# Slots in two halves of a batch, tiles in the order in which they become full, and 12 of 16 output groups summed beside the tiles

### What is the reference?

```python
def attn(x):
    q, k, v = split(x @ W_qkv.T, 3)
    q, k = relu(q) + EPS, relu(k) + EPS
    kv = einsum('bnd,bne->bde', k, v)
    z = 1.0 / (einsum('bnd,bd->bn', q, k.sum(axis=1)) + EPS)
    return einsum('bne,fe->bnf', einsum('bnd,bde,bn->bne', q, kv, z), W_out) + b_out

def ffn(x):                                   # E = 8 experts, K = 2, D = 256, H = 512
    top_vals, top_idx = top_k(x @ router_w.T, 2)
    top_w = softmax(top_vals)
    h = square(relu(einsum('nd,edh->enh', x, w1)))
    y = einsum('enh,ehd->end', h, w2)
    return sum over the 2 chosen experts of top_w * y[expert, row]

x = layernorm(x + attn(x))
out = layernorm(x + ffn(x))
```

### Which lines change?

The slots of a batch are given out in two halves of 2048 rows each, and the tiles are numbered in the order in which their last row can arrive, over both batches; a tile that one batch leaves part-filled is filled on by the next. This makes 141 tiles, not 142, and loads of tiles wait for the scatters of only as many half batches as they can hold rows of (tiles below 24 for the first half of batch 0, below 56 for batch 0, below 88 for the first half of batch 1). The routing on VectorE has more operations for it, in both batches, and the table of the tiles' experts is compared against 24 starts in two operations, not 8 in one. The first 12 groups of output are summed beside the tiles, a new one every 5.5 steps, and 4 are left for after the last tile; their loads are all issued at once, and their results go to a buffer of their own.

```diff
     NG = NT // GT
-    ST = 2 * NT + E - 1
-    NS = B * ST
+    HT = NT // 2
+    NQ = B * 2
+    NS = 2 * B * NT + 2 * E - 3
     NWD = (NS + 7) // 8
+    NSL = NWD * 8
+    SURE = [(q + 1) * 2 * HT - (E - 1) for q in range(NQ)]
+    FULL = {1: 2 * NT + E - 1, 2: 6 * HT + E - 1}
+    KNOWN = FULL[1] // 8 * 8 + 8
+    LATER = 2 * NT
+    OUTS = (NQ - 1) * HT // GT
+    LEFT = HT // GT
...
         PEEL = 24
         COUNT_STEP = 8
-        OUT_ROUND = ST // 8 + 2
-        assert 8 * OUT_ROUND >= ST + 8 and NS // 8 == OUT_ROUND + NT // 4 - 1
+        OUT_AT = [FULL[1] + 3 + 11 * g // 2 for g in range(OUTS)]
+        OUT_FROM = OUT_AT[0] // 8 * 8
+        OUT_END = OUT_AT[-1] + 17
+        assert OUT_AT[NT // GT] >= FULL[2] + 3
...
-            for b in range(B):
-                sp.dma_start(xs_v[:, b * ST:(b + 1) * ST, :],
-                             PADROW[:, :].rearrange("p (o c) -> p o c", o=1).broadcast_to([P, ST, ROW])).then_inc(s_fill[b], 16)
-
-
-            sp.wait_ge(s_scat[0], 16 * 2 * NT)
+            for b, own in enumerate((slice(0, KNOWN), slice(KNOWN, NSL))):
+                sp.dma_start(xs_v[:, own, :],
+                             PADROW[:, :].rearrange("p (o c) -> p o c", o=1).broadcast_to([P, own.stop - own.start, ROW])).then_inc(s_fill[b], 16)
+
+
+            sp.wait_ge(s_scat[0], 16 * 2 * HT)
             sp.wait_ge(u_mm, B * NT)
...
-            with sp.Fori(1, ST // 8) as i:
+            ready = [SURE[q] // 8 for q in range(NQ)]
+            assert ready[0] >= 2
+            with sp.Fori(1, ready[0]) as i:
                 for v in range(4):
                     load_pair(i * 4 + v, v)
-            for q in range(ST // 8 * 4, ST // 2):
-                load_pair(q, q % 4)
-            sp.wait_ge(s_scat[1], 16 * 2 * NT)
+            sp.wait_ge(s_scat[1], 16 * 2 * HT)
+            with sp.Fori(ready[0], ready[1]) as i:
+                for v in range(4):
+                    load_pair(i * 4 + v, v)
+            sp.wait_ge(s_scat[2], 16 * 2 * HT)
...
-            for q in range(ST // 2, OUT_ROUND * 4 + 4):
+            stored = 0
+            for q in range(ready[1] * 4, (NS + 1) // 2):
+                if q == ready[2] * 4:
+                    sp.wait_ge(s_scat[3], 16 * 2 * HT)
                 load_pair(q, q % 4)
-            for g in range(1, NG + 1):
-                for v in range(4):
-                    q = (OUT_ROUND + g) * 4 + v
-                    if q < NS // 2:
-                        load_pair(q, v)
-                    if v == 3 and g >= 2:
-                        store_rows(g - 2)
-            store_rows(NG - 1)
+                if OUT_AT[stored] + 23 <= 2 * q + 1:
+                    store_rows(stored)
+                    stored += 1
+            store_rows(stored)
             for v in range(8):
                 sp.wait_ge(s_y[v], results(NS, v))
             sp.wait_ge(y_mm, NS)
-
-            def store_group(g):
+            for g in range(LEFT):
+                for k in range(2):
+                    sp.dma_start(YW[0][:, g, k, :, :], yr_v[:, k, (OUTS + g) * GT:(OUTS + g + 1) * GT, :]).then_inc(s_yt[g], 16)
+            for g in range(stored + 1, OUTS):
+                store_rows(g)
+            for g in range(LEFT):
                 sp.wait_ge(x1_rdy, (B * NG + g) + 1)
-                sp.dma_start(of[:, NT + g * GT:NT + (g + 1) * GT, :], KS[:, g % 2, :, :]).then_inc(s_ot[g % 2], 16)
-
-            for g in range(NG):
-                if g >= 2:
-                    sp.wait_ge(s_yt[g % 2], 32 * (g // 2))
-                for k in range(2):
-                    sp.dma_start(YW[g // 4][:, g % 4, k, :, :],
-                                 yr_v[:, k, NT + g * GT:NT + (g + 1) * GT, :]).then_inc(s_yt[g % 2], 16)
-                if g >= 3:
-                    store_group(g - 3)
-            for g in range(NG - 3, NG):
-                store_group(g)
+                sp.dma_start(of[:, (OUTS + g) * GT:(OUTS + g + 1) * GT, :], YO[:, g, :, :]).then_inc(s_ot[g % 2], 16)
...
                 nc.gpsimd.indirect_dma_start(
                     out=x_slots, out_offset=bass.IndirectOffsetOnAxis(ap=IDX[:, b, k, t:t + 1], axis=0),
-                    in_=X[:, t + b * NT, :], in_offset=None).then_inc(s_scat[b], 16)
+                    in_=X[:, t + b * NT, :], in_offset=None).then_inc(s_scat[2 * b + t // HT], 16)
...
+            def result(j):
+
+                scatter_result(j, j % 8)
+                for g, at in enumerate(OUT_AT):
+                    for k in range(2):
+                        if j != min(at - 2 + 3 * k, NS - 1):
+                            continue
+                        if k == 0 and g % (NT // GT) == 0:
+                            for v in range(8):
+                                pool.wait_ge(s_y[v], 16 * len(range(v, FULL[1 + g // (NT // GT)], 8)))
+                        add_rows(g, k)
...
+            rounds(PEEL // 8, LATER // 8 - 1)
+            pe.wait_ge(eid_rdy, 2)
+            rounds(LATER // 8 - 1, ROUNDS)
             w = words_of(ROUNDS - 1, 2)
...
             pe.wait_ge(y_ev, NS)
-            for g in range(NG):
+            for g in range(LEFT):
...
+            for s in range(OUT_FROM, OUT_END):
+                if s < NS + 3:
+                    act_step(s, s % 8)
+                for g, at in enumerate(OUT_AT):
+                    if s == at + 10:
+                        out_sqrt(g)
+                    elif s in (at + 15, at + 16):
+                        for t in range(2):
+                            out_apply(g, 2 * (s - at - 15) + t)
...
-                V.tensor_copy(SE[:, :], start_e)
-                then(V.tensor_tensor(CNT[:, :], SI[:, :, NT - 1:NT].rearrange("p e o -> p (e o)"), start_e, ALU.subtract))
+                then(V.tensor_tensor(SEP[:, 0, :], start_e, PREV[:, :], ALU.subtract))
                 V.tensor_tensor(flat(SX[:, :, :]), flat(SX[:, :, :]), PS[:, 0, COUNTS], ALU.add).then_inc(cnt_used, 1)
 
-            def route_slots_a(b):
-
-                then(V.tensor_scalar(CI[:, :], CNT[:, :], float(P - 1), None, ALU.add))
-                then(V.tensor_scalar(CI[:, :], CI[:, :], 7, None, ALU.arith_shift_right))
-                then(V.tensor_copy(NTL[:, :], CI[:, :]))
-                then(V.tensor_tensor_scan(TBI[:, :], ONE[:, 0:1].broadcast_to([P, E]), NTL[:, :], 0.0, ALU.mult, ALU.add))
-                then(V.tensor_tensor(TBX[:, :], TBI[:, :], NTL[:, :], ALU.subtract))
-                then(V.tensor_scalar(PD[:, 0, :], TBX[:, :], float(P), float(b * ST * P), ALU.mult, ALU.add))
-                then(V.tensor_tensor(OFF[:, :], PD[:, 0, :], SE[:, :], ALU.subtract))
+            def over_h(a):
...
+            def over_h(a):
+
+                return bc(a.rearrange("p (h o) e -> p h o e", o=1), [P, 2, HT, E])
+
+            def by_half(a):
+
+                return a.rearrange("p (h t) e -> p h t e", h=2)
+
+            def route_floors(b):
+
+                last = SI[:, :, :].rearrange("p e (h t) -> p h e t", h=2)[:, :, :, HT - 1:HT].rearrange("p h e o -> p h (e o)")
+                then(V.tensor_tensor(CH[:, :, :], last, bc(SEP[:, 0:1, :], [P, 2, E]), ALU.subtract))
+                if b == 0:
+                    V.tensor_copy(PREV[:, :], CH[:, 1, :])
+                    V.tensor_copy(SEP[:, 1, :], SEP[:, 0, :])
+                    then(V.tensor_copy(CHI[:, :, :], CH[:, :, :]))
+                else:
+                    V.tensor_copy(CHI[:, 0, :], CH[:, 0, :])
+                    then(V.tensor_tensor(MM[:, 1, :], CH[:, 0, :], AL[:, 3, :], ALU.max))
+                    then(V.tensor_tensor(MM[:, 2, :], MM[:, 1, :], CH[:, 0, :], ALU.subtract))
+                    V.tensor_tensor(SEP[:, 1, :], SEP[:, 0, :], MM[:, 2, :], ALU.subtract)
+                    then(V.tensor_tensor(CH[:, 1, :], CH[:, 1, :], MM[:, 2, :], ALU.add))
+                    then(V.tensor_scalar(CHI[:, 1, :], CH[:, 1, :], float(P - 1), None, ALU.add))
+                then(V.tensor_scalar(CHI[:, :, :], CHI[:, :, :], 7, 7, ALU.arith_shift_right, ALU.logical_shift_left))
+                then(V.tensor_copy(AL[:, 1:3, :] if b == 0 else FL[:, :, :], CHI[:, :, :]))
+
+            def part_tile(seen, r):
+
+                then(V.tensor_tensor(MM[:, 0, :], seen, AL[:, r, :], ALU.is_gt))
+                then(V.scalar_tensor_tensor(out=AL[:, r + 1, :], in0=MM[:, 0, :], scalar=float(P), in1=AL[:, r, :], op0=ALU.mult, op1=ALU.add))
+
+            def route_places(b):
+
+                if b == 0:
+                    part_tile(CH[:, 1, :], 2)
+                else:
+                    then(V.tensor_tensor(AL[:, 4, :], FL[:, 0, :], AL[:, 3, :], ALU.max))
+                    part_tile(MM[:, 1, :], 4)
+                    then(V.tensor_tensor(AL[:, 6, :], FL[:, 1, :], AL[:, 5, :], ALU.max))
+                r = 3 * b
+                own = slice(r, r + 3)
+
+                def line(a):
+                    return a.rearrange("p r e -> p (r e)")
+
```

(256 more changed lines are left out.)

12 lines of the change are left out of this document (8 added, 4 removed).

### Where does the old version spend its time?

The page is one execution under the profiler, slowest core; times in us unless marked ns, Lnnn a source line. Parts: engine busy times, 40 slices in busy tenths (PEclk is TensorE's granted clock), DMA queues, the critical chain, the costliest instruction groups (busy, mean ns, idle before and its releaser), DMA issues.

```text
span 799.8 us, 20741 instructions
## 1 busy us (share of the span) xinstructions
PE 696.8 (87%) x7111; PEld 623.1 (78%) x7112; DVE 559.9 (70%) x1814; ACT 385.9 (48%) x674; POOL 401.3 (50%) x344
## 2 busy tenths in 40 slices
PE   5999988889589870989999999999999999999473
PEld 4888866668578750979999999999999999998242
DVE  4676846988975696988565665566777777777376
ACT  1135454333211155555555555555666666666144
POOL 0246561433247775225777777754544544554321
PEclk9999999999789996999999999999999999999688
DMA  9960000999112323224444444426556576752784
GB/s 284 362 202 1 1 2 0 295 336 335 36 47 101 107 97 112 87 72 127 130 148 148 139 147 139 145 90 134 130 128 163 145 175 159 170 145 80 237 272 149
DMA packets 92550, 115.46 MB, mean 144 GB/s; under 512 B 7618, under 2 KB 82510, under 8 KB 92496
## 3 DMA queue, kind: packets, MB, share of 16 engines
q1 hardware_dynamic: 71088, 72.56, 30.5%
q0 software_dynamic: 21408, 42.23, 18.3%
HBM read 53.65 MB, written 62.94 MB: 146 GB/s over the span
## 4 chain that ended last, share of the span: by engine, by line
PE 60%; DVE 14%; POOL 12%; issue 6%; DMA 4%; ACT 3%; SPq 0%; ACTq 0%; DVEq 0%; POOLq 0%
PE PS L705 21%; PE PS L721 20%; POOL x_slots L429 10%; PE PS L565 4%; PE PS L593 3%; PE PS L682 3%; PE PS L579 3%; PE PS L547 2%; DMA W<-y_rows 2%; POOL y_rows L436 1%; DVE X L1128 1%; DMA BB<-in_L_attn_b_out_dram 1%; PE PS L793 1%; DVE SG L1036 1%; DVE VAR L1104 1%
## 5 line engine op out<-in xcount | busy, mean ns | idle before, releaser
L436 POOL DMA_INDIRECT y_rows<-Qb,YID x142 | 150.7, 1062 | 169.8 <-ACT Qb L910 155.2
L705 PE MATMUL PS<-Qb,W 128*128 128x128 f16 x3408 | 214.5, 220 | 3.4 <-DVE Qb L1403 1.6
L721 PE MATMUL PS<-W,Qb 128*128 x1704 | 209.1, 273 | 0.7 <-ACT Qb L910 0.7
L705 PEld LDWEIGHTS PS<-Qb,W 128*128 x3408 | 196.4, 98 | 6.0 <-issue 3.8
L721 PEld LDWEIGHTS PS<-W,Qb 128*128 128x128 f16 x1704 | 160.7, 98 | 17.4 <-issue 1.0
L429 POOL DMA_INDIRECT x_slots<-X,IDX x128 | 130.2, 1018 | 57.6 <-issue 38.7
L890 ACT ACTIVATE Qb<-PS 128x512 f32<-128x512 f32 x142 | 85.0, 598 | 136.2 <-PE PS L705 135.0
L1403 DVE COPY Qb<-PS 128x512 f16<-128x512 f16 x142 | 60.4, 425 | 111.3 <-PE PS L682 110.2
L1429 DVE TENSOR_TENSOR Qb<-Qb 128x512 f16<-128x512 f32 x142 | 98.9, 697 | 4.9
L896 ACT ACTIVATE Qb<-Qb 128x512 f32<-128x512 f32 x142 | 89.4, 630 | 4.5
L565 PE MATMUL PS<-WKR,XT 128*128 128x264 f32 x384 | 62.7, 320 | 20.9 <-issue 7.7
(11 more groups left out here) (199 smaller groups left out, 873.3 us busy)
## 6 DMA issues: line engine op xcount, KB each, us to landing
x_slots<-PADROW SPq DMA_DIRECT2D x2, 9230.0 KB, 48.1
Qb<-x_slots SPq DMA_DIRECT2D x71, 260.0 KB
X<-in_L_attn_x_dram SPq DMA_DIRECT2D x16, 512.0 KB, 8.4
W<-y_rows SPq DMA_DIRECT2D x16, 512.0 KB, 5.7
W<-in_L_ffn_w_dram SPq DMA_DIRECT2D x14, 512.0 KB, 8.7
out_dram<-KS SPq DMA_DIRECT2D x12, 512.0 KB, 3.5
STG<-y_rows POOLq DMA_DIRECT2D x8, 512.0 KB, 6.2
KS<-y_rows POOLq DMA_DIRECT2D x8, 512.0 KB, 6.2
```

The lines of the kernel that those rows point to most:

```text
L436: nc.gpsimd.indirect_dma_start(out=y_rows, out_offset=bass.IndirectOffsetOnAxis(ap=YID[:, j % 16, :], axis=0), in_=YS[:, v, :], in_offset= ...
L705: last = nc.tensor.matmul(PS[:, 2 + v % 4, hc * P:(hc + 1) * P], w1_block(w, c, wp, hc), XTF[:, v % 2, (2 * c + xp) * P:(2 * c + xp + 1) * P],
L721: last = nc.tensor.matmul(PS[:, 6 + v % 2, 0:D], HHL[:, v % 2, hp, c * P:(c + 1) * P], w2_block(w, c, wp), start=(n == 0), stop=(n == 3 * ...
```

### What were the times without the change?

| | |
|---|---|
| time, median of 3 runs | 807.67 us (804.98 to 808.2) |
| the profiled execution's own time | 801.54 us |
| its span | 799.8 us, mean granted TensorE clock 0.96 |
| busy share of TensorE, VectorE, ScalarE, GpSimd | 87%, 70%, 48%, 50% |
| chain that ended last, by engine | PE 60%, DVE 14%, POOL 12%, issue 6%, DMA 4%, ACT 3% |
| DMA | 115.46 MB, mean 144 GB/s |

### Faster or slower?

New time over old: 0.9733, so faster.

The changed kernel takes 783.98 us (median of 4 runs, 783.58 to 788.42) against 806.44 us (median of 4): a ratio of 0.9733, with a 95% interval from 0.969 to 0.9776, so by the ratio 21.5 us less, with 18 to 25 as bounds.

What follows compares the result with a forecast made beforehand. TensorE was taken to bound the tile stage, groups run one behind another the end, and VectorE's work the start. Sum: -2.9 - 19 - 7 + 9 = -20 us, from 807.67 to 788 us, range 777 to 799.

Steps and rivals of the forecast that it cites:

- The end: After the last tile: groups run one behind another at 4.8 us each, so four fewer take off 19 us.
- The groups that move: Beside the tiles: four more groups, one in 5.5 steps, put VectorE at 80 to 85%; TensorE should keep its pace.
- The feared 0.5 us in each step: Tile stage: VectorE or its DMA waits hold TensorE up in 70 steps, 35 us back, 823 us; slower was given 0.06.
- The start: Before and at the first tiles: early load gives 7 us, 5 us more VectorE work stands against it, 2 us net.
- the 7 us that the early load frees: Before the first tile's copy: VectorE is idle for 6.94 us, so an earlier load gives 7 us at most.
- one tile fewer: Tile stage: TensorE sets the pace at 2.88 us a tile, so one tile fewer takes 2.9 us off.
- The 4 us: First steps of the tile stage, where VectorE is full: 4 us lost to the longer routing and wider tables.

### Why the forecast of 788 us was right

The forecast was 20 us less, 788 us with 777 to 799 as range; the measured time is 783.98 us. The main cause is the number of output groups after the last tile: with the last four groups of the kernel before left out and nothing else changed, it took 784.93 us in place of 806.83, and the new order with 8 groups still at the end took 802.67 us, ratio 0.9966 (0.9928 to 1.0005), no gain clear of the noise. Step by step, with intervals between the same events of the traces:

- **The end: four groups fewer were to take off 19 us.** Right, and a little too small: from the last result transfer to the end it is 59.5 us before and 38.0 after, 21.5 us for four groups or 5.4 each. The forecast took the mean of seven intervals, 4.8 us. But the groups are not alike. Cut to four groups, the kernel before scales them (783.20 - 771.10) / 3 = 4.0 us apart, with their loads issued early. In the whole kernel before the fourth is scaled by 776.02 us and the eighth by 796.38, 5.1 us apart, and a second load of result rows, 6.34 us long, stands on the chain of waits at 763.83 us. The groups that go away were the dear ones, which the mean hides.
- **The groups that move were to cost TensorE nothing beside the tiles, with VectorE at 80 to 85%.** Right in the main. VectorE came to 78.23 of 95 us (82%) with TensorE at 94.38 of 95. With the four moved groups left out altogether the kernel took 782.5 us, 1.5 us less by the medians. In the trace the cost shows in one place, the end of TensorE's loop over the tiles: two steps take 9.51 us there and 6.23 without the groups, 3.3 us. The feared 0.5 us in each step did not come: in the steps between loop ends late in the stage TensorE ran on at 2.88 us a tile.
- **The start was to give back only 2 us, as VectorE's routing eats 5 of the 7 us that the early load frees.** Right: from the start of the giving out of slots to the first product it is 104.0 us before and 102.2 after. VectorE reaches the end of the attention's work 5.3 us later after that start (101.8 in place of 96.5 us), and its 6.94 us of idle time before the first tile are used up to the last. The split in halves is what keeps the start from growing: with one wait more, for all scatters of batch 0, that interval was 108.4 us and the time 788.82 us.
- **In the tile stage one tile fewer was to take 2.9 us off, and the routing of batch 1 to cost 4 in the first steps.** The net was mis-sized: 1 us more was forecast for the stage, 3.4 was measured (420.0 to 423.4 us from the first product to the last result transfer). The 4 us were estimated from no row. In the changed kernel's trace the loss is 3.3 us at the loop's end, as above, 1.4 in the first two steps (5.87 us in place of 4.43, at a mean granted clock of 0.69 in place of 0.87 from 320 to 330 us) and 1.0 in short waits on VectorE between 360 and 400 us (0.24 + 0.47 + 0.94 us in place of one of 0.65). The 2.9 us of the tile stand against it. The figure holds to some 1.4 us, by which the stage differed between the kernel before and the same kernel cut to four groups at the end (420.0 and 421.4 us), alike up to there.

That the traces give 19.9 us from the giving out of slots on, just as the forecast had added up, is in part luck: the end gained 2.5 us more than forecast and the stage lost 2.3 us more. The range did not need this luck.

The routing's passes can be priced one by one: in batch 0 a pass over 128x256 takes 0.42 us (0.61 for the one that reads a transposed array), one over 128x8 0.17, and the table's compare went from 0.74 us (128x568) to 1.35 (128x1152) and 0.75 (128x576). The Trainium skill, "VectorE: DVE Perf Modes", section "The TRN2 errata — SBUF-src ops pay a fixed extra latency per instruction", gives (N + 151) / 0.96 ns for a float32 addition of two tensors of N columns. By that estimate it is 0.424 us at 256, 0.166 at 8 and 1.357 at 1152, and the trace agrees with each to 0.01 us. A pass over 8 columns thus costs two fifths of one over 256, and the longer routing pays for the number of its passes beside their size.

### What carries over to other kernels?

Price what leaves the end of a program by the pieces that leave, not by the mean of all (here 5.4 us each, not 4.8), and prove it in the old kernel by leaving them out; here that gave the whole gain at once. Work put beside a stage that another engine sets was nearly free here, with VectorE at 82%: four groups cost 1.5 to 3.3 us there and 21.5 at the end. What they did cost showed at the end of TensorE's loop. An earlier start bought with more work on the engine that ends the stage before was worth the idle time of that engine (6.94 us) less that work (5.3 us), 1.6 us, and 1.8 were measured.

### What did the runs show of the hardware?

Two passes of VectorE over 4 columns on the changed kernel's last chain took more than ten times their usual time. VectorE and GpSimd after the tiles (two timelines, the first VectorE's):

```profile
758.31 1.82 DVE L1125 TENSOR_SCALAR VAR<-MV 128x4 f32<-128x4 f32 x1
...
760.81 2.26 DVE L1216 TENSOR_TENSOR NW<-NW,VAR 128x4 f32<-128x4 f32 x1
...
766.30 0.16 DVE L1216 TENSOR_TENSOR NW<-NW,VAR 128x4 f32<-128x4 f32 x1
```

```profile
757.76 2.35 POOL L494 TENSOR_TENSOR W<-W 128x1024 f32<-128x1024 f32 x1 [0.66 <-DMA W<-y_rows]
760.71 2.34 POOL L494 TENSOR_TENSOR W<-W 128x1024 f32<-128x1024 f32 x1 [0.61 <-DMA W<-y_rows]
```

Each ends where GpSimd's addition ends: 760.13 beside 760.11 us, and 763.07 beside 763.05. The same operation with GpSimd idle takes 0.16 us. The Trainium skill, "SBUF — State Buffer", section "Summary: rules for kernel authors", says that of the two the second to issue "fully blocks until the first finishes" when VectorE's instruction has two SBUF inputs or runs in a two-port mode; for the pass with two inputs (at 760.81 us) the trace agrees, and for the one with one input (at 758.31 us) no row shows the mode. The wait is on the chain that ended last, with 1.66 + 2.10 = 3.8 us of the 38.0; moving the additions was not tried. It is not new with the change: on the chain of the kernel before such passes take 2.21 us at 758.08 us, 2.24 at 779.14 and 2.10 at 783.55.

In three places here TensorE's products ran at the lower clock after it had stood still. In the changed kernel with one wait more, for all scatters of batch 0, its first product of 24 passes, after 17.86 us without work and eight short transposes, took 2.74 us, and 1.34 us in the steady state of the changed kernel. The granted clock there reads 0.50 from 328 to 332 us, which is 1.2 of 2.4 GHz. The same level stood behind the gaps of 0.79 and 1.00 us at the end of the loop. In the middle of the stage it came and went from trace to trace: behind the products that count for batch 1, one product took 2.72 us at 0.50 in two of the kernels, which cost 1.6 and 1.9 us in that step, and 1.50 us at 1.00 in the changed one, although TensorE had stood there for 0.95 and 0.96 us just before.

Code that is the same in two kernels reached the same operation of the routing at 216.37 us in one execution and at 222.38 in another, with a granted clock from 60 to 140 us of 0.99 and 0.94. That the clock is the whole cause is not shown. Whoever compares stages of two traces should count from an event inside them, not from the start of the span.
